# A cross-attention and recurrence network on one core: token loads behind the maxima, attended values packed by DMAs, GpSimd's sums behind two norms

## The chip, the cores and the metric

The kernel runs on one core of a Trainium2 chip. Engines of the core are TensorE (PE, with its weight loads apart as PEld), VectorE (DVE), ScalarE (ACT), GpSimd (POOL) and SyncE (SP, which here only issues DMAs). The metric is the device time in microseconds (us) of one execution; lower is better.

## The reference

Four layers stand behind one another. The input x has 4 batches of 256 tokens of 256 channels (1024 tokens in all), the context 4 batches of 512 tokens. The first layer is an attention of 16 heads of 16 channels, whose queries come from x and whose keys and values come from context and x together; its output goes through a projection, an RMS norm and an MLP:

```
q = latents @ q_w + q_b                       # latents = x
kv = concat([context, latents]) @ kv_w + kv_b
attn = softmax(where(mask, q . k / DH, -inf))
attn_out = (attn . v) @ out_w + out_b + residual
out = rmsnorm(attn_out, postnorm_w)
out = gelu(out @ mlp_w1 + mlp_b1) @ mlp_w2 + mlp_b2 + residual
```

Two recurrent layers (a token mix with a scan along the tokens, then a gated product) follow. The fourth layer has two attentions of 16 heads of 128 channels over the context and a last MLP; a layer norm stands ahead of each of the three:

```
x = x + cross_attention(layernorm(x), context)
x = x + cross_attention(layernorm(x), context)
x = x + gelu(layernorm(x) @ w_fc1 + b_fc1) @ w_fc2 + b_fc2
```

## The kernel before

Every engine has a program of its own, written by hand in the order in which it runs, and semaphores (`wait_ge`, `then_inc`) join them. All tensors stay in SBUF; one large region, ARENA, is laid out anew for each layer, so most operands are called `arena` in the profile.

The first attention goes by quads of four heads: 16 quads, numbered 4b to 4b+3 in batch b. Its order is a table of slots, one for each column score product (12 to a quad, `T_END` = 192 in all). At slot t TensorE runs `column_scores(t)` (L773, keys by queries), a row score product of a later quad (L757, L760), the products by the values that lag behind (`by_values`, L790), and what the table `SIDE` puts there: "C" makes keys and queries of a batch from the tokens, "V" its values (L711), "RK" and "RQ" spread keys and queries over rows, "M" transposes the row maxima of a quad, "B" spreads the softmax sums. Of these, "M" of quad q is at slot 12q-8, "B" at 12q+17, the last "V" unit of batch b+1 at 48b+33, and the first "C" unit of batch b+2 at 48b+45. Column scores of quad q begin at slot 12q.

A row maximum must stand in the queries as one more row before the column scores of its quad. DVE finds it, "M" transposes it, ScalarE copies it to a small tile (L1728), and SP moves it into the queries by two DMAs (`max_rows(q)`, L536, 2 KB each). SP also loads a batch's tokens (`load_tokens`, L518 and L519, 512 and 256 KB) into the tile HTOK, as soon as the values of the batch before have been made from it. SP takes its list in order: a DMA whose semaphore has not come holds all that is behind it. The list has, for b = 0 and 1, maxima 4b+1 and 4b+2, the wait for the last "V" unit of batch b+1, the tokens of batch b+2, then maxima 4b+3 and 4b+4.

The attended values of a quad come out of TensorE as four blocks of 32 rows, of which 16 hold a head's values, one their softmax sum. ScalarE copies them out, DVE takes the reciprocal (L1330), and POOL multiplies and adds the value bias (L2085, L2087) into AT, which has four groups of 128 rows with half of the rows empty. The output projection (L815) runs over these four groups for each of eight token tiles, with weights OW that are padded with zeros in the same way:

```
for g in range(G0):
    last = mm(PS[:, i % 4, 0:E], AT[:, g, i * P:(i + 1) * P], OW[:, g, :], start=g == 0, stop=g == G0 - 1)
```

DVE adds the residual (L1347), takes the norm's statistics (L1236, L1242), and normalises; TensorE transposes (L632) and runs the MLP (`mlp`, first product L645). Its weights W1 and W2 are the two DMAs L554 and L555; the next layer's weights (3 MB) are L552.

`norm` (DVE) is used four times: statistics, a small copy (L1250, layer norm only) for which ScalarE waits with the square root (L1684), then eight normalisations (L1256 for the RMS norm, L1258 for the three layer norms), each of which counts `n_hat` up by one. TensorE transposes the tiles, ScalarE copies them out and splits off a rounded part (L1869), and DVE subtracts that part (`rows_low`, L1496, both operands in SBUF) before the products begin. At the first layer norm POOL splits the weights of the second head (L1979, L1981); at the last it adds the bias of the last MLP to X (L2151, eight tiles), which DVE uses at the very end. Both follow the last addition to X.

Of the kernel before, what the change touches and what calls it, by code (L numbers as in the profile page):

```python
# [16 lines left out]
P = 128  # L17
B, T, E = 4, 256, 256
TC = 512
N = B * T  # L20
# [158 lines left out]
def build(nc, d, out, stop=9):  # L179
# [74 lines left out]
    AT = c0(G0 * N, "p (g n) -> p g n", g=G0)  # L254
    OW = c0(G0 * E, "p (g e) -> p g e", g=G0)
# [24 lines left out]
    PICK_RAW = AT.rearrange("p g n -> p (g n)")[:, 0:16 * P]  # L280
# [138 lines left out]
    p_mul, p_at, ld_max = sem("p_scaled"), sem("p_attn"), sem("ld_max_rows")  # L419
# [89 lines left out]
    with block:  # L509
# [3 lines left out]
        def _(sp):  # L513
# [23 lines left out]

            sp.wait_ge(p_side, PLACE["V", 0, 2] + 1)
            load_tokens(1)
            max_rows(0)  # L540
            for b in range(B):
                max_rows(4 * b + 1)
                max_rows(4 * b + 2)
                if b + 2 < B:

                    sp.wait_ge(p_side, PLACE["V", b + 1, 2] + 1)
                    load_tokens(b + 2)
                max_rows(4 * b + 3)
                if b + 1 < B:
                    max_rows(4 * b + 4)  # L550
            sp.wait_ge(p_side, PLACE["RQ", B - 1, HP0 - 1] + 1)
            sp.dma_start(RWA[:, :], d["rw1"]).then_inc(ld_rw[0], 16)  # L552
            sp.wait_ge(p_st, T_END)
            sp.dma_start(W1_0, d["w1_0"]).then_inc(ld_mlp[0], 16)  # L554
            sp.dma_start(W2_0, d["w2_0"]).then_inc(ld_mlp[0], 16)  # L555
# [65 lines left out]
        def _(pe):  # L621
# [58 lines left out]
            def perceiver():  # L680
# [128 lines left out]
                for i in range(NT):  # L809
                    if i % 2 == 0:  # L810
                        pe.wait_ge(p_at, 4 * (i // 2) + 4)
                    if i >= 4:
                        pe.wait_ge(p_x, i - 3)
                    for g in range(G0):
                        last = mm(PS[:, i % 4, 0:E], AT[:, g, i * P:(i + 1) * P], OW[:, g, :], start=g == 0, stop=g == G0 - 1)  # L815
                    last.then_inc(p_op, 1)
# [1159 lines left out]
        def _(pool):  # L1976
# [48 lines left out]
            def cross(a):  # L2025
# [31 lines left out]
                if a == 0:  # L2057
                    pool.wait_ge(r_x[1], 2 * NT)
                    for k in range(2):
                        split_projection(0, 1, 1, k, 5 + k)  # L2060
# [21 lines left out]
            for q in range(QUADS):  # L2082
                heads = AT[:, q % 4, (q // 4) * T:(q // 4 + 1) * T]
# [58 lines left out]
            if stop >= 3:  # L2142
# [6 lines left out]
                pool.wait_ge(a_x, 2 * NT)  # L2149
                for i in range(NT):  # L2150
                    ins = pool.tensor_tensor(XR3[:, i, :], X[:, i, :], BROW[:, 2, :], ALU.add)  # L2151
# [38 lines left out]
def layout(t):  # L2190
# [33 lines left out]
    a["ow"] = chan(heads(f["L0_xattn_out_w"].T).T)  # L2224
# [94 lines left out]
```

## Time and profile before

| what | value |
|---|---|
| three runs | 1969.43, 1970.26, 1971.28 us (median 1970.26) |
| profiled execution: its time, its span | 1970.21 us, 1968.4 us |
| busy share of PE, PEld, DVE, ACT, POOL | 91%, 70%, 72%, 48%, 28% |
| mean granted clock of TensorE | 0.966 of full speed (2.4 GHz; the lower level is 1.2 GHz, 0.50) |
| first attention with its output projection | to about 326 us |
| recurrent layers, then the two attentions and the last MLP | from about 357 us, from about 809 us |

An engine's busy share is an average over stages with different limits. In the rows, times count from the span's start; a row of the timeline gives start, duration, engine, line and operation, then in brackets how long the engine was idle before it and what ended that.

### The profile page before, as it was taken

Reading aid. Unit: us, or ns where it says so; the run is one execution under the profiler, and the core shown is the slowest. Engines: PE = TensorE matmul, PEld = TensorE weight load, DVE = VectorE, ACT = ScalarE, POOL = GpSimd, SP = SyncE. Lnnn points to the kernel's source line nnn. Section 1 sums busy time; section 2 is a strip of 40 time slices with the busy share of each in tenths; the row PEclk is TensorE's granted clock in tenths of the full one; section 3 lists DMA queues with packets and bytes.
Section 4 is the critical chain, followed back from the end, with each engine's and each line's share of the span. In section 5 each row is a group of like instructions: output and inputs, shape, how many; then the busy total and the mean of one; then the engine's idle time right before and its main releaser. Section 6 shows DMA issues by size and latency. Waiting matters only on the chain.

```text
span 1968.4 us, 31038 instructions
## 1 busy us (share of the span) xinstructions
PE 1791.2 (91%) x10160; PEld 1374.7 (70%) x10160; DVE 1418.1 (72%) x3152; ACT 952.0 (48%) x2055; POOL 549.7 (28%) x976
## 2 busy tenths in 40 slices
PE   6988998989887886799999999998999999999969
PEld 4555555634443443589888988896898889888858
DVE  6666772159967686578788887876787878887864
ACT  2544563131333233455555555554555555555542
POOL 3000001003311135043434343431434343434240
PEclk9999999989999998899999999998999999999989
DMA  3000002020200011000000000000000000000000
GB/s 141 6 11 17 1 2 107 14 93 0 86 0 0 0 44 62 14 15 18 21 15 21 8 21 13 21 9 14 9 23 15 21 9 21 19 16 8 24 22 22
DMA packets 18507, 48.42 MB, mean 25 GB/s; under 512 B 2292, under 2 KB 8823, under 8 KB 16631
## 3 DMA queue, kind: packets, MB, share of 16 engines
q1 hardware_dynamic: 18424, 47.34, 7.3%
q8 instruction: 49, 0.80, 0.2%
q14 instruction: 34, 0.28, 0.0%
HBM read 46.22 MB, written 1.05 MB: 24 GB/s over the span
## 4 chain that ended last, share of the span: by engine, by line
PE 51%; DVE 6%; ACT 3%; issue 3%; DVEq 0%; POOL 0%; ACTq 0%
PE psum L968 43%; PE psum L1094 5%; ACT arena L1892 1%; DVE small L1537 1%; DVE a_probs_low L1567 1%; DVE x_by_token L1562 1%; PE psum L632 1%; PE psum L1038 0%; PE psum L1174 0%; DVE small L1549 0%; PE psum L1210 0%; DVE small L1547 0%; PE psum L1059 0%; DVE small L1543 0%; DVE arena L1258 0%
## 5 line engine op out<-in xcount | busy, mean ns | idle before, releaser
L2031 POOL TENSOR_TENSOR arena<-arena,small 128x32 f32<-128x32 f32 x256 | 61.2, 239 | 679.0 <-DVE small L1549 679.0
L1892 ACT ACTIVATE arena<-psum,small 128x512 f32<-128x512 f32 x256 | 175.7, 686 | 111.4 <-DVE small L1543 108.0
L1567 DVE TENSOR_TENSOR a_probs_low<-psum,a_probs_high 128x512 fp32r<-128x512 f32 x256 | 176.1, 689 | 0.5 <-ACT a_probs_high L1901 0.5
L1537 DVE TENSOR_REDUCE small<-psum 128x1 f32<-128x512 f32 x256 | 174.5, 682 | 1.7 <-PE psum L968 1.7
L2032 POOL TENSOR_SCALAR arena<-arena,small 128x480 f32<-128x480 f32 x256 | 170.8, 667 | 0.0
L968 PE MATMUL psum<-a_probs_high,a_values_high 128*128 128x256 f32 x512 | 147.4, 288 | 20.5 <-DVE a_probs_low L1567 14.4
L1762 ACT ACTIVATE a_keys_high<-psum,arena 128x512 fp32r<-128x512 f32 x128 | 88.0, 688 | 154.6 <-PE psum L968 154.6
L2113 POOL TENSOR_TENSOR arena<-arena 128x512 f32<-128x512 f32 x64 | 80.1, 1253 | 286.0 <-DVE arena L1370 217.6
L1094 PE MATMUL psum<-selections,arena 128*128 128x128 f32 x1024 | 153.0, 272 | 0.5 <-POOL arena L2032 0.5
L1901 ACT ACTIVATE a_probs_high<-psum 128x512 fp32r<-128x512 f32 x256 | 151.4, 592 | 1.5
L968 PE MATMUL psum<-a_value_weights_high,ctx_high 128*128 128x256 f32 x512 | 145.5, 284 | 0.0
L968 PE MATMUL psum<-a_probs_high,a_values_low 128*128 128x256 f32 x512 | 144.6, 282 | 0.0
L968 PE MATMUL psum<-a_probs_low,a_values_high 128*128 128x256 f32 x512 | 144.2, 282 | 0.0
L968 PE MATMUL psum<-a_value_weights_high,ctx_low 128*128 128x256 f32 x512 | 144.1, 281 | 0.0
L968 PE MATMUL psum<-a_value_weights_low,ctx_high 128*128 128x256 f32 x512 | 143.8, 281 | 0.0
L1760 ACT ACTIVATE a_values_high<-psum 128x512 fp32r<-128x512 f32 x128 | 76.5, 598 | 136.8 <-PE psum L968 136.7
L1735 ACT ACTIVATE arena<-psum 128x512 f32<-128x512 f32 x192 | 108.5, 596 | 56.9 <-PE psum L773 53.6
L1094 PEld LDWEIGHTS psum<-selections,arena 128*128 128x128 f32 x1024 | 121.2, 140 | 14.2 <-POOL arena L2032 1.0
L1393 DVE SCALAR_TENSOR_TENSOR a_keys_low<-psum,arena,a_keys_high 128x512 fp32r<-128x512 f32 x128 | 95.7, 749 | 32.3 <-ACT a_keys_high L1762 32.1
L968 PEld LDWEIGHTS psum<-a_probs_high,a_values_high 128*128 128x128 f32 x512 | 96.6, 189 | 31.0 <-issue 28.4
L968 PE MATMUL psum<-a_keys_high,a_queries_high 128*128 128x512 f32 x256 | 108.3, 423 | 5.7 <-ACT arena L1892 3.4
L1555 DVE TENSOR_TENSOR a_heads_low<-psum,a_heads_high 128x256 fp32r<-128x256 f32 x128 | 54.3, 424 | 79.4 <-ACT a_heads_high L1897 79.4
(279 smaller groups left out, 5046.8 us busy)
## 6 DMA issues: line engine op xcount, KB each, us to landing
arena<-in_wp SPq DMA_DIRECT2D x32, 257.0 KB, 2.6
arena<-in_w SPq DMA_DIRECT2D x4, 1024.0 KB, 6.1
ctx_by_channel<-in_wqt SPq DMA_DIRECT2D x2, 2048.0 KB, 11.2
ctx_by_channel<-in_wof SPq DMA_DIRECT2D x2, 2048.0 KB, 8.4
arena<-in_wv SPq DMA_DIRECT2D x16, 256.0 KB, 2.7
arena<-in_wo SPq DMA_DIRECT2D x32, 128.0 KB, 2.0
rwkv_weights<-in_rw SPq DMA_DIRECT2D x1, 3040.0 KB, 9.8
arena<-in_rw SPq DMA_DIRECT2D x1, 3040.0 KB, 9.9
```

Of the source, the lines that this page charges most:

```text
L968: ins = mm(out, x[u], y[v], start=k == 0 and j == 0, stop=k == len(lhsTs) - 1 and j == len(PARTS) - 1)
L1094: ins = pe.transpose(PS[:, T_BANKS[n % 2], k * P:(k + 1) * P], P3[:, n % 4, k * P:(k + 1) * P], IDENT)
L1393: ins = dve.scalar_tensor_tensor(dst, bank, WB[p][:, WHICH[what]:WHICH[what] + 1], high.bitcast(F32), ALU.add, ALU.subtract)
L1537: dve.tensor_reduce(small(0, n, p), PS[:, n % 2, :], AX.X, ALU.max).then_inc(a_mx, 1)
L1567: dve.tensor_tensor(PT3[n // 2 % 2][1][:, :, cols], PS[:, T_BANKS[n % 2], :].rearrange("p (k n) -> p k n", k=KT3), PT3[n // 2 % 2][0][:, : ...
L1735: A(PT0[c % 4][:, r, :], PS[:, 4 + t % 2, :], ACT.Exp, scale=1.0 / D0).then_inc(p_exp, 1)
L1760: ins = A(dst, bank.rearrange("p (k n) -> p k n", k=2), ACT.Copy)
L1762: ins = A(dst, bank, ACT.Identity, bias=WB[p][:, WHICH[what]:WHICH[what] + 1])
L1892: A(P3[:, n % 4, :], PS[:, n % 2, :], ACT.Exp, bias=small(1, n, p), scale=SCALE3, accum_out=small(2, n, p)).then_inc(a_exp, 1)
L1901: A(PT3[n // 2 % 2][0][:, :, (n % 2) * P:(n % 2 + 1) * P], PS[:, T_BANKS[n % 2], :].rearrange("p (k n) -> p k n", k=KT3), ACT.Copy).then_i ...
L2032: pool.tensor_scalar(row[:, LEAD:], row[:, LEAD:], rec, 1.0, ALU.mult, ALU.mult).then_inc(a_p, 1)
L2113: pool.tensor_tensor(by_batch(H.RS[it % 2]), H.SE[it % 2][:, :, 0:T], by_batch(H.RC[:, ct, :]), ALU.mult).then_inc(r_rs[h], 1)
```

## The change

It has three parts.

First, SP's list in the first attention: the tokens of batch b+2 stand behind the maxima of quad 4b+3 instead of ahead of them.

Second, POOL writes a quad's products into a ring of eight slots, AQ, still in blocks of 32 rows, and SP copies the 16 rows of each head into a packed AT of two groups (`pack(q)`: four DMAs of 16 x 256 elements, 16 KB each, from SBUF to SBUF). `pack(q)` waits for POOL's product of quad q and for the landing of the packing before it. Packing q-3 stands behind the maxima of quad q; the last three stand among the loads of the next weights. POOL waits, from quad 8 on, for the packing of the quad eight before. The output projection waits for packings instead of POOL's products, and runs over two groups instead of four; OW is 256 KB instead of 512 KB. AQ, AT and OW together take 512 columns less of ARENA.

Third, POOL waits for `n_hat` before two pieces of its work: the split of the second head's weights waits for all eight normalisations of the first layer norm, the addition of the last bias for those of the last norm.

```diff
-    AT = c0(G0 * N, "p (g n) -> p g n", g=G0)
-    OW = c0(G0 * E, "p (g e) -> p g e", g=G0)
+    AQ = c0(8 * T, "p (k n) -> p k n", k=8)
+    AT = c0(CT * N, "p (g n) -> p g n", g=CT)
+    OW = c0(CT * E, "p (g e) -> p g e", g=CT)
...
+            def pack(q):
+                sp.wait_ge(p_at, q + 1)
+                if q:
+                    sp.wait_ge(ld_at, 64 * q)
+                m, cols = q % 4, slice(q // 4 * T, (q // 4 + 1) * T)
+                for j in range(4):
+                    to = (m % 2) * 4 * D0 + j * D0
+                    sp.dma_start(AT[to:to + D0, m // 2, cols], AQ[R0 * j:R0 * j + D0, q % 8, :]).then_inc(ld_at, 16)
...
-            for b in range(B):
-                max_rows(4 * b + 1)
-                max_rows(4 * b + 2)
-                if b + 2 < B:
-                    sp.wait_ge(p_side, PLACE["V", b + 1, 2] + 1)
-                    load_tokens(b + 2)
-                max_rows(4 * b + 3)
-                if b + 1 < B:
-                    max_rows(4 * b + 4)
+            for q in range(1, QUADS):
+                max_rows(q)
+                if q >= 3:
+                    pack(q - 3)
+                if q % 4 == 3 and q // 4 + 2 < B:
+                    sp.wait_ge(p_side, PLACE["V", q // 4 + 1, 2] + 1)
+                    load_tokens(q // 4 + 2)
             sp.wait_ge(p_side, PLACE["RQ", B - 1, HP0 - 1] + 1)
             sp.dma_start(RWA[:, :], d["rw1"]).then_inc(ld_rw[0], 16)
+            pack(QUADS - 3)
+            pack(QUADS - 2)
             sp.wait_ge(p_st, T_END)
             sp.dma_start(W1_0, d["w1_0"]).then_inc(ld_mlp[0], 16)
+            pack(QUADS - 1)
             sp.dma_start(W2_0, d["w2_0"]).then_inc(ld_mlp[0], 16)
...
                     if i % 2 == 0:
-                        pe.wait_ge(p_at, 4 * (i // 2) + 4)
+                        pe.wait_ge(ld_at, 16 * 4 * (4 * (i // 2) + 4))
                     if i >= 4:
                         pe.wait_ge(p_x, i - 3)
-                    for g in range(G0):
-                        last = mm(PS[:, i % 4, 0:E], AT[:, g, i * P:(i + 1) * P], OW[:, g, :], start=g == 0, stop=g == G0 - 1)
+                    for g in range(CT):
+                        last = mm(PS[:, i % 4, 0:E], AT[:, g, i * P:(i + 1) * P], OW[:, g, :], start=g == 0, stop=g == CT - 1)
...
                 if a == 0:
                     pool.wait_ge(r_x[1], 2 * NT)
+                    pool.wait_ge(n_hat, 2 * NT)
                     for k in range(2):
                         split_projection(0, 1, 1, k, 5 + k)
...
-                heads = AT[:, q % 4, (q // 4) * T:(q // 4 + 1) * T]
+                heads = AQ[:, q % 8, :]
+                if q >= 8:
+                    pool.wait_ge(ld_at, 16 * 4 * (q - 7))
                 pool.wait_ge(p_side_dve, DONE[PLACE["B", q, 0]][1])
...
                 pool.wait_ge(a_x, 2 * NT)
+                pool.wait_ge(n_hat, 4 * NT)
                 for i in range(NT):
                     ins = pool.tensor_tensor(XR3[:, i, :], X[:, i, :], BROW[:, 2, :], ALU.add)
```

On SP, from the maxima of quad 2 on, the list before reads as follows (`p_max_rows0` and `p_max_rows1` are the two copies of the small tile; `in_ctxT` and `in_xT` are the tokens of a batch).

```order
L536 DMA p_queries_53<-p_max_rows0_54 1x4x128 [waits p_side_act]
L536 DMA p_queries_53<-p_max_rows0_54 1x4x128
L518 DMA rwkv1_weights<-in_ctxT 128x2x512 [waits p_side]
L519 DMA rwkv1_weights<-in_xT 128x2x256
L536 DMA p_queries_53<-p_max_rows1_55 1x4x128 [waits p_side_act]
L536 DMA p_queries_53<-p_max_rows1_55 1x4x128
L536 DMA p_queries_53<-p_max_rows0_54 1x4x128 [waits p_side_act]
L536 DMA p_queries_53<-p_max_rows0_54 1x4x128
```

In the changed kernel the same place reads:

```order
L538 DMA p_queries_53<-p_max_rows0_54 1x4x128 [waits p_side_act]
L538 DMA p_queries_53<-p_max_rows0_54 1x4x128
L538 DMA p_queries_53<-p_max_rows1_55 1x4x128 [waits p_side_act]
L538 DMA p_queries_53<-p_max_rows1_55 1x4x128
L549 DMA arena<-arena 16x256 [waits p_attn]
L549 DMA arena<-arena 16x256 x3
L520 DMA rwkv1_weights<-in_ctxT 128x2x512 [waits p_side]
L521 DMA rwkv1_weights<-in_xT 128x2x256
L538 DMA p_queries_53<-p_max_rows0_54 1x4x128 [waits p_side_act]
L538 DMA p_queries_53<-p_max_rows0_54 1x4x128
L549 DMA arena<-arena 16x256 [waits ld_packed,p_attn]
L549 DMA arena<-arena 16x256 x3
```

The tokens of batch 2 have moved behind the maxima of quad 3 and behind packing 0 (four issues of 16 x 256); packing 1 stands behind the maxima of quad 4.

At the end of the first attention SP's list before has the maxima of quad 15, the next layer's weights, W1 and W2 of the MLP and the weights after those.

```order
L536 DMA p_queries_53<-p_max_rows1_55 1x4x128 [waits p_side_act]
L536 DMA p_queries_53<-p_max_rows1_55 1x4x128
L552 DMA rwkv1_weights<-in_rw1 128x6080 [waits p_side]
L554 DMA arena<-in_w1_0 128x2048 [waits p_col_scores]
L555 DMA arena<-in_w2_0 128x2048
L559 DMA arena<-in_rw2 128x6080 [waits mlp_x]
```

In the changed kernel, from the packing behind the maxima of quad 15 on:

```order
L549 DMA arena<-arena 16x256 [waits ld_packed,p_attn]
L549 DMA arena<-arena 16x256 x3
L564 DMA rwkv1_weights<-in_rw1 128x6080 [waits p_side]
L549 DMA arena<-arena 16x256 [waits ld_packed,p_attn]
L549 DMA arena<-arena 16x256 x3
L549 DMA arena<-arena 16x256 [waits ld_packed,p_attn]
L549 DMA arena<-arena 16x256 x3
L568 DMA arena<-in_w1_0 128x2048 [waits p_col_scores]
L549 DMA arena<-arena 16x256 [waits ld_packed,p_attn]
L549 DMA arena<-arena 16x256 x3
L570 DMA arena<-in_w2_0 128x2048
L574 DMA arena<-in_rw2 128x6080 [waits mlp_x]
```

Packing 12 now stands ahead of the next layer's weights (`in_rw1`), 13 and 14 between these and W1, and 15 between W1 and W2.

On TensorE the output projection before reads (one row for a tile's first product, one for the others of two tiles or one):

```order
L815 MATMUL psum<-arena 128x256 [waits p_attn,p_rowmax,ld_l0]
L815 MATMUL psum<-arena 128x256 x7
L815 MATMUL psum<-arena 128x256 [waits p_attn]
L815 MATMUL psum<-arena 128x256 x7
L815 MATMUL psum<-arena 128x256 [waits p_x,p_attn]
L815 MATMUL psum<-arena 128x256 x3
L815 MATMUL psum<-arena 128x256 [waits p_x]
L815 MATMUL psum<-arena 128x256 x3
L815 MATMUL psum<-arena 128x256 [waits p_x,p_attn]
L815 MATMUL psum<-arena 128x256 x3
L815 MATMUL psum<-arena 128x256 [waits p_x]
L815 MATMUL psum<-arena 128x256 x3
```

In the changed kernel:

```order
L830 MATMUL psum<-arena 128x256 [waits ld_packed,p_rowmax,ld_l0]
L830 MATMUL psum<-arena 128x256 x3
L830 MATMUL psum<-arena 128x256 [waits ld_packed]
L830 MATMUL psum<-arena 128x256 x3
L830 MATMUL psum<-arena 128x256 [waits p_x,ld_packed]
L830 MATMUL psum<-arena 128x256
L830 MATMUL psum<-arena 128x256 [waits p_x]
L830 MATMUL psum<-arena 128x256
L830 MATMUL psum<-arena 128x256 [waits p_x,ld_packed]
L830 MATMUL psum<-arena 128x256
L830 MATMUL psum<-arena 128x256 [waits p_x]
L830 MATMUL psum<-arena 128x256
```

Each of the eight tiles has lost two of its four products, and every second tile waits for packings (`ld_packed`) where it waited for POOL's products (`p_attn`). The lists of DVE and ScalarE are the same in both kernels.

## Rows read from the trace of the kernel before

**Rows 1.** The page's first line: span of the profiled execution.

```profile
span 1968.4 us, 31038 instructions
```

**Rows 2.** Timeline, SP and PE at the second token load, 172 to 178 us.

```profile
172.53 0.60 SPq L518 DMA_DIRECT2D rwkv_weights<-in_ctxT  x1
...
173.83 1.31 SPq L536 DMA_DIRECT2D p_queries<-p_max_rows  x2
...
177.47 0.79 PE L773 MATMUL psum<-p_queries,p_keys 128*128 128x512 f32 x1 [3.48 <-DMA p_queries<-p_max_rows]
```

**Rows 3.** Busy time by stretch: PE, PEld, DVE, ACT, POOL, then clock, DMA.

```profile
90.66:113.48 22.82, 17.61 (x105) 11.08 (x106) 11.75 (x15) 9.19 (x17) 1.21 (x2) 0.85 0.12 36
...
167.33:189.08 21.75, 17.20 (x105) 10.83 (x106) 11.76 (x15) 9.19 (x17) 1.21 (x2) 0.84 0.11 37
...
242.93:258.77 15.84, 14.77 (x105) 9.48 (x105) 11.76 (x15) 8.97 (x17) 1.21 (x2) 1.00 0.01 2
```

**Rows 4.** Busy time of the stretch right after the wait of rows 2.

```profile
177.40:180.00 2.60, 2.53 (x12) 1.36 (x12) 0.84 (x1) 1.02 (x2) 0.00 (x0) 0.50 0.00 0
```

**Rows 5.** Timeline of the seam from the first attention to its MLP.

```profile
295.70 0.44 SPq L552 DMA_DIRECT2D rwkv_weights<-in_rw  x1
...
310.16 0.43 SPq L555 DMA_DIRECT2D arena<-in_w  x1
...
312.23 13.98 PE L815 MATMUL psum<-arena 128*128 128x256 f32 x64
...
315.09 0.48 POOL L2087 TENSOR_SCALAR arena<-arena,channel_vectors 128x256 f32<-128x256 f32 x1
...
326.24 0.42 DVE L1347 TENSOR_TENSOR x_by_token<-psum,ctx_by_channel 128x256 f32<-128x256 f32 x1 [0.97 <-PE psum L815]
...
334.03 18.26 PE L645 MATMUL psum<-arena 128*128 128x512 f32 x42 [0.87 <-ACT arena L1693]
```

**Rows 6.** DMA issues of the whole span: count, KB each, us to landing.

```profile
arena<-in_w SPq DMA_DIRECT2D x4, 1024.0 KB, 6.1
...
arena<-in_wo SPq DMA_DIRECT2D x32, 128.0 KB, 2.0
rwkv_weights<-in_rw SPq DMA_DIRECT2D x1, 3040.0 KB, 9.8
```

**Rows 7.** Timeline of the last norm: POOL and DVE.

```profile
1906.45 5.64 POOL L2151 TENSOR_TENSOR arena<-x_by_token,row_vectors 128x256 f32<-128x256 f32 x8 [0.52 <-DVE x_by_token L1656]
...
1907.81 0.75 DVE L1250 TENSOR_SCALAR small<-mean_var 128x8 f32<-128x8 f32 x1
...
1909.18 4.36 DVE L1258 TENSOR_SCALAR arena<-x_by_token,mean_var,token_rstd 128x256 f32<-128x256 f32 x8
...
1916.70 2.50 DVE L1496 TENSOR_TENSOR a_rows_low<-arena,a_rows_high 128x512 fp32r<-128x512 f32 x4 [3.16 <-ACT a_rows_high L1869]
```

**Rows 8.** Timeline of the middle layer norm, at which POOL has no work.

```profile
1363.90 0.17 DVE L1250 TENSOR_SCALAR small<-mean_var 128x8 f32<-128x8 f32 x1
...
1364.68 2.68 DVE L1258 TENSOR_SCALAR arena<-x_by_token,mean_var,token_rstd 128x256 f32<-128x256 f32 x8
...
1370.52 2.50 DVE L1496 TENSOR_TENSOR a_rows_low<-arena,a_rows_high 128x512 fp32r<-128x512 f32 x4 [3.16 <-ACT a_rows_high L1869]
```

**Rows 9.** The recurrence's scan on DVE: ns shortest, median, longest of 64.

```profile
L1370 DVE TENSOR_TENSOR_SCAN arena<-arena x64: 1220/1230/2134, 439.5 to 756.1; 128x514 f32<-128x514 f32 x64
```

**Rows 10.** Timeline, one such scan and POOL's product that starts with it.

```profile
480.37 1.09 POOL L2113 TENSOR_TENSOR arena<-arena 128x512 f32<-128x512 f32 x1 [4.31 <-PE psum L948]
480.41 2.13 DVE L1370 TENSOR_TENSOR_SCAN arena<-arena 128x514 f32<-128x514 f32 x1
```

**Rows 11.** Timeline of the first layer norm.

```profile
812.73 1.28 ACT L1684 ACT_TABLE_LOAD   x1
...
814.60 2.68 DVE L1258 TENSOR_SCALAR arena<-x_by_token,mean_var,token_rstd 128x256 f32<-128x256 f32 x8
...
835.38 0.24 POOL L2031 TENSOR_TENSOR arena<-arena,small 128x32 f32<-128x32 f32 x1 [23.05 <-DVE small L1549]
```

More of the change, by code:

```diff
@@ L279, in build @@
     HTOK = RWA[:, 2 * CT * (KEYS0 + T):2 * CT * (KEYS0 + T) + CT * KEYS0].rearrange("p (c n) -> p c n", c=CT)
-    PICK_RAW = AT.rearrange("p g n -> p (g n)")[:, 0:16 * P]
+    PICK_RAW = AQ.rearrange("p k n -> p (k n)")[:, 0:16 * P]
     cm = Carve()
@@ L418, in build @@
     p_st, p_exp, p_av, p_ave = sem("p_col_scores"), sem("p_exp"), sem("p_av"), sem("p_av_out")
-    p_mul, p_at, ld_max = sem("p_scaled"), sem("p_attn"), sem("ld_max_rows")
+    p_mul, p_at, ld_at, ld_max = sem("p_scaled"), sem("p_attn"), sem("ld_packed"), sem("ld_max_rows")
     side_done = {"act": p_side_act, "dve": p_side_dve}
@@ L2223, in layout @@
     a["rows01"] = np.ascontiguousarray(ctx[:, 0:2].reshape(B, 2, CT, P).transpose(3, 2, 0, 1))
-    a["ow"] = chan(heads(f["L0_xattn_out_w"].T).T)
+    a["ow"] = chan(f["L0_xattn_out_w"])
     a["w1_0"], a["w2_0"] = chan(f["L0_xattn_mlp_w1"]), chan(f["L0_xattn_mlp_w2"])
```

## The prediction

> **What bounds the kernel now.** I read the page first. The span is 1968.4 us [rows 1]; the profiled execution took 1970.21 us, so 1.8 us lie around the span, and the median of the three runs shown (1970.26 us) is the same within 0.05 us. TensorE is busy nine tenths of the span (the table above), so a gain has to come out of a stretch in which TensorE waits for something else, or out of products that go away. Most of the span belongs to the last two attentions, which the change touches only at their edges. So I read, in this order, the timeline of SP and PE in the first attention, the busy times between like points of it, the timeline of the seam from the first attention to its MLP, and the timelines of the three norms at which DVE normalises eight token tiles.
>
> In the first attention the reader is to see one wait, which occurs twice. SP issues the tokens of a batch (in the second case those of batch 3, L518 and L519) at 172.53 us, only then the maxima of quad 7 (L536, two issues from 173.83), and TensorE's first column scores of that quad (L773) start at 177.47 after 3.48 us without work [rows 2]. SP was not busy before that: its token load waited for a TensorE unit of slot 48b+33, while the maxima had left ScalarE around slot 48b+28 and were wanted at slot 48b+36. The price is more than the wait. Between POOL's products of three like pairs of quads TensorE runs the same 105 products: 22.82 us and 21.75 us in batches 0 and 1, 15.84 us in batch 2, which loads no tokens [rows 3]. The idle time does not explain all of that. The clock does the rest: right after the wait TensorE is granted 0.50, its lower level of 1.2 GHz [rows 4], and its products take longer for some microseconds.
>
> **Part 1, tokens behind the next maxima.** The maxima of quad 4b+3 now leave SP some eight slots before they are wanted, then come four packing issues, then the tokens. An issue took 0.44 us (the weights, L552) [rows 5] to 0.65 us (the maxima, 1.31 for two) [rows 2], so the four are 1.8 to 2.6 us. The tokens go out where they went before, since they wait for the same TensorE unit, and are wanted twelve slots later, about a quad's 15.84 us [rows 3]. In the second case everything issued with them had landed 4.94 us after their issue (172.53 to 177.47) [rows 2]. So nothing replaces the wait. The gain is (22.82 - 15.84) + (21.75 - 15.84) = 12.9 us. Its low bound is the idle time alone, 2 x 3.48 = 7.0 us; I take 12.9, because the third stretch is the same work without the load and therefore without the slow clock.
>
> **Part 2, sixteen packings of four small DMAs.** SP gets 1.8 to 2.6 us per quad beside the 1.3 us of the maxima, in a quad of 12 slots; packing q-3 waits for a product which POOL finished about nine slots before the maxima of quad q are ready, and for a landing a whole quad old. POOL's ninth product and those after it wait for a packing eight quads back. I cost both at nothing: idle SP time hides them. Without that cover each microsecond by which a packing holds SP beyond a quad's 15.84 us would reach the next maxima, and TensorE's column scores behind them.
>
> **Part 3, the seam.** The output projection (L815) is 64 records in 13.98 us from 312.23, so 0.218 us each [rows 5]. Half of them go: a tile takes 0.87 us instead of 1.75, and tiles 0 to 5 are done at 317.5. Tiles 6 and 7 now wait for the last packing instead of for POOL. POOL ends its last product at 315.09 + 0.48 = 315.57 [rows 5]. Three issues of 0.44 to 0.65 us precede the last DMA's issue: 316.9 to 317.5. From issue to landing, 128 KB of weights took 2.0 us [rows 6]; the second DMA of the maxima, which like these goes from SBUF to SBUF, was issued at about 174.5 and released TensorE at 177.47, so 3.0 us with the tokens ahead of it [rows 2]. So the packing lands between 318.9 and 320.5; I take 319.8, nearer to the maxima because they are the same kind of copy. The last two tiles then take 1.75 us at the full clock and 3.5 us at half of it, if the clock is down after the pause as it was after the wait [rows 4]; I take 2.6. TensorE ends at 322.4 instead of 326.21: a gain of 3.8 us, with bounds 5.6 (318.9 + 1.75) and 2.2 (320.5 + 3.5). DVE follows as before, its last addition starting right at TensorE's end (326.24) [rows 5].
>
> Two things stand in SP's queue there. The weights of the next layer (L552, issued at 295.70, landed 9.8 us later) [rows 5, 6] now have a packing ahead of them and packings 13 and 14 behind, so packing 13 lands at about 308, packing 14 at about 312: both before POOL's 315.57. And W2 of the MLP (L555) moves from 310.16 behind the last packing, to about 318; with 6.1 us [rows 6] it lands at 324, and the MLP's first product, at 334.03 before [rows 5], would want it at 330.2. That cover is 6 us; nothing is charged.
>
> **Part 4, POOL's residual behind the last norm.** Before the last MLP POOL's eight additions (L2151, 5.64 us from 1906.45) lie beside DVE's norm. There a tensor_scalar on 8 columns (L1250) takes 0.75 us, and from the first of the eight normalisations (L1258, 4.36 us) to the first subtraction behind ScalarE (L1496) it is 1916.70 - 1909.18 = 7.52 us [rows 7]. In the middle norm, where POOL is idle, the same are 0.17 us, 2.68 us and 1370.52 - 1364.68 = 5.84 us [rows 8]. All of this is on the path, as the products behind wait for the subtractions: 0.58 + 1.68 = 2.26 us are to be had. But the additions then run from about 1911.3 to 1916.9, and the subtractions, now from 1914.4, have two SBUF operands each. A DVE scan with two SBUF operands took 2.13 us when a POOL product started with it, against a median of 1.23 [rows 9, 10]: 0.9 us lost. Two subtractions precede the first product, so up to 1.8 us come back; an addition of POOL is only 0.70 us long and a subtraction meets it somewhere within, so I take 0.4 each. That leaves 1.5 us, with bounds 0.5 and 2.3.
>
> The Trainium skill (page "SBUF — State Buffer", section "Who interferes with whom") says that a DVE instruction with two SBUF inputs contends with a GpSimd instruction that reads SBUF, and that the one issued second fully blocks until the other is done. By that rule alone the two subtractions wait one addition each at most, and the term would be 2.26 - 1.41 = 0.85 us. The scan beside POOL's product [rows 10] agrees with it; no run here has these two instructions side by side.
>
> **Part 5, weights behind the first of the three norms, and the smaller load.** POOL's split of the second head's weights moves from before 812.73 to behind 814.60 + 2.68 = 817.3. The norm does not get shorter, for ScalarE's table load there (812.73 to 814.01) is what DVE waits for [rows 11]. POOL is next wanted at 835.38 [rows 11], 18 us later, and the second head's products start after that; nothing is charged. The output weights' load falls from 512 to 256 KB in a row of loads long before their use: nothing.
>
> **Sum.** 12.9 + 3.8 + 1.5 = 18.2 us. 1970.2 - 18.2 = **1952.0 us**. From the bounds the forecast's own range is 1949.5 (12.9 + 5.6 + 2.3) to 1960.5 (7.0 + 2.2 + 0.5); its upper part rests on the idle time alone and I hold it unlikely above 1955.
>
> **Rivals.** (a) The seam gives nothing. The last packing lands only at 323.0 or later, since the chain of packings 13 to 15 stands behind 3 MB of weights in SP's queue and each waits for the one before. For it: that order, and 9.8 us for the weights [rows 6]. Against it: 3 us between packing 14 and POOL's last product. Then 1970.2 - 12.9 - 1.5 = 1955.8 us. Chance 0.13.
>
> (b) The change moves the wait rather than ends it: the tokens, queued behind the packing, come late to the next batch's first unit, or the maxima land late for another reason, at each batch as in [rows 2]. One half of part 1 is then lost: 1952.0 + 6.5 = 1958.5 us. Against it, twelve slots of cover. Chance 0.09.
>
> (c) Slower. The small copies hold SP: a packing waits for its predecessor's landing while the next maxima stand behind it in SP's queue. It decides from the point where four issues and a landing take longer than a quad leaves, about 14 us (15.84 - 1.3), and in the last quads less. With 2.5 us lost in each of the 13 quads that have a packing ahead of their scores: 1952.0 + 32.5 = 1984.5 us. Against it: 3 us landing of the maxima [rows 2]. Chance 0.04.
>
> (d) Neither wait nor port hurts at the seam and at the last norm: 1949.5 us, the forecast's low end.
>
> **How the numbers follow.** Forecast with (d) 0.74, (a) 0.13, (b) 0.09, (c) 0.04. The predicted time is the forecast's, 1952.0. The range goes from 1949 up to 1957, which takes in (a) and leaves (b), (c) and the thin upper part of the forecast out. Within 0.2% of 1970.26 (3.9 us, about what a measurement of this kernel can tell from no change) are 1966 to 1974, where no case lies; I leave 0.02 for it. Faster 0.94, slower 0.04.
>
> **What would show it.** Right: no wait of TensorE's column scores for the maxima; the first two of the three stretches near 15.9 us; half as many records in the output projection, with a pause before its last quarter until about 320 on the old time axis; L1250 at 0.17 us and eight normalisations in 2.7 us before the last MLP, with four subtractions that take more than the 2.50 us of before [rows 7] while POOL adds. Wrong: a new wait for packed values longer than 5 us, column scores that wait for a DMA in every quad, or the clock at 0.50 in stretches of the first attention in which it was at 1.00.

## The result and the profile after

The changed kernel took 1953.61 us in the median of four runs (1953.25 to 1955.93), the kernel before 1970.77 us beside it (four runs, 1969.43 to 1972.24). The ratio is 0.9915, with a 95% interval of 0.9898 to 0.9932: faster by 13 to 20 us. Forecast were 1952.0 us, in 1949 to 1957. The profiled execution is the longest of the four, 1955.93 us, and that matters below. Its page begins:

```profile
span 1954.1 us, 31062 instructions
PE 1779.9 (91%) x10128; PEld 1365.2 (70%) x10128; DVE 1416.8 (73%) x3152; ACT 952.8 (49%) x2055; POOL 552.8 (28%) x976
```

**Tokens and maxima.** SP's timeline at the second of the two places, which answers to [rows 2]. The maxima of quad 7 go out at 157.81 and the packing behind them; the tokens wait for TensorE's unit until 166.29. No column score (L788) of this kernel waits for a DMA any more.

```profile
157.81 1.28 SPq L538 DMA_DIRECT2D p_queries<-p_max_rows  x2
159.19 2.44 SPq L549 DMA_DIRECT2D arena<-arena  x4
166.29 0.61 SPq L520 DMA_DIRECT2D rwkv_weights<-in_ctxT  x1
166.94 0.61 SPq L521 DMA_DIRECT2D rwkv_weights<-in_xT  x1
```

The three like stretches between POOL's products, in the columns of [rows 3] (PE, PEld, DVE, ACT, POOL, clock, DMA share, GB/s). All three are 15.84 us with the same 14.77 us of products at full clock; the first two move 54 GB/s of tokens meanwhile, the third 5.

```profile
91.42:107.26 15.84, 14.77 (x105) 9.48 (x106) 11.75 (x15) 8.98 (x17) 1.21 (x2) 1.00 0.18 54
161.09:176.93 15.84, 14.77 (x105) 9.48 (x106) 11.75 (x15) 8.98 (x17) 1.22 (x3) 1.00 0.18 55
230.84:246.68 15.84, 14.77 (x105) 9.48 (x109) 11.75 (x15) 8.98 (x17) 1.21 (x2) 1.00 0.02 5
```

**The seam**, which answers to [rows 5]. Tiles 0 to 5 are 24 records now. POOL ends its last product at 303.82; the four issues of the last packing take 2.40 us and its landing releases TensorE at 307.49, after 2.08 us without work. Then the last two tiles take 3.64 us, with 0.53 of the clock granted.

```profile
300.06 5.34 PE L830 MATMUL psum<-arena 128*128 128x256 f32 x24
...
302.51 0.73 POOL L2105 TENSOR_TENSOR arena<-arena 128x256 f32<-128x256 f32 x1 [6.69 <-DVE arena L1345]
303.34 0.48 POOL L2107 TENSOR_SCALAR arena<-arena,channel_vectors 128x256 f32<-128x256 f32 x1
303.85 2.40 SPq L549 DMA_DIRECT2D arena<-arena  x4
307.49 3.64 PE L830 MATMUL psum<-arena 128*128 128x256 f32 x8 [2.08 <-DMA arena<-arena]
```

**The last norm**, which answers to [rows 7]: 0.17 us and 2.68 us, as in the norm without work on POOL [rows 8]. POOL's additions now start in the gap behind them and lie beside the four subtractions, which take 4.39 us instead of 2.50.

```profile
1895.87 0.17 DVE L1265 TENSOR_SCALAR small<-mean_var 128x8 f32<-128x8 f32 x1
1896.66 2.68 DVE L1273 TENSOR_SCALAR arena<-x_by_token,mean_var,token_rstd 128x256 f32<-128x256 f32 x8
1899.48 6.87 POOL L2172 TENSOR_TENSOR arena<-x_by_token,row_vectors 128x256 f32<-128x256 f32 x8 [5.48 <-DVE arena L1273]
1902.49 4.39 DVE L1511 TENSOR_TENSOR a_rows_low<-arena,a_rows_high 128x512 fp32r<-128x512 f32 x4 [3.16 <-ACT a_rows_high L1884]
1904.77 0.48 PE L983 MATMUL psum<-a_rows_high,mlp_weights_high 128*128 128x512 f32 x1 [3.64 <-DVE a_rows_low L1511]
```

**The first norm**, which answers to [rows 11]: the table load still ends last ahead of the normalisations, and POOL's split (L1994 and after) has moved behind them.

```profile
797.03 1.28 ACT L1699 ACT_TABLE_LOAD   x1
798.90 2.67 DVE L1273 TENSOR_SCALAR arena<-x_by_token,mean_var,token_rstd 128x256 f32<-128x256 f32 x8
801.71 0.19 POOL L2003 TENSOR_TENSOR arena<-arena,one 128x2 f32<-128x2 f32 x1 [28.43 <-issue]
```

**Where the time went, stage by stage.** The table gives, for one profiled execution of each kernel (t1 to t11 are the experiments below), the differences between the starts of like instructions, in us: POOL's first product of the first attention; from it to the last; from there to DVE's first scan of the recurrence; to the small copy of the first layer norm (L1250 before, L1265 after); to that of the middle one; to the aggregation of the last (L1242, L1257); to TensorE's first product of the last MLP; to DVE's last addition. "Order", "pack" and "POOL" say which of the change's parts the kernel has.

| kernel | has | first product | 16 quads | to scan | to norm 1 | to norm 2 | to norm 3 | to product | to end |
|---|---|---|---|---|---|---|---|---|---|
| before | none | 73.10 | 241.17 | 125.22 | 371.20 | 553.21 | 543.24 | 11.00 | 47.74 |
| changed | all | 73.85 | 228.66 | 121.92 | 370.57 | 555.77 | 544.43 | 9.57 | 46.82 |
| changed, again (t9) | all | 73.78 | 228.68 | 121.86 | 371.17 | 553.28 | 543.20 | 9.57 | 46.84 |
| t1 | order | 71.30 | 228.33 | 125.48 | 370.73 | 555.40 | 545.98 | 11.01 | 46.81 |
| t2 | pack | 74.30 | 239.31 | 121.71 | 371.12 | 553.01 | 543.20 | 11.00 | 47.85 |
| t3 | POOL | 73.82 | 238.89 | 125.29 | 371.21 | 553.05 | 543.19 | 9.57 | 46.82 |
| t4 | order, pack | 73.91 | 228.66 | 121.54 | 370.26 | 555.72 | 544.24 | 11.01 | 47.95 |
| t5 | all, tail unpacked | 74.16 | 228.71 | 120.70 | 370.53 | 555.55 | 544.14 | 9.56 | 47.23 |
| t6 | all, additions later | 74.50 | 228.73 | 121.83 | 371.16 | 553.17 | 543.21 | 8.74 | 46.82 |
| t7 | t5 and t6 | 73.27 | 228.65 | 120.72 | 370.53 | 555.55 | 544.27 | 8.73 | 47.55 |
| t8 | all, two queues | 74.12 | 228.73 | 121.15 | 370.48 | 555.68 | 544.21 | 9.56 | 47.13 |
| t10 | t7, busy decoders | 73.29 | 228.68 | 120.62 | 371.20 | 553.00 | 545.47 | 7.94 | 45.31 |
| t11 | t10, busy seam | 73.40 | 228.67 | 117.98 | 373.60 | 553.38 | 543.37 | 9.17 | 45.29 |

The columns that the change touches (16 quads, to scan, to product) repeat within 0.4 us in all kernels that have the same part (t10 and t11 apart, which add work there); only the quads of the old order do not. The two columns of the decoders (to norm 2 and to norm 3) mostly take one of two forms, some 2.5 us and 1 us apart.

### The profile page after: what moved, and what is told of

It reads as the page before. It is cut to its first block, busy times and chain, and to the rows that moved or that the text cites. A ratio compares the mean times of both kernels' runs of the same rounds, so it can differ in the third digit from the quotient of the medians.

```text
span 1954.1 us, 31062 instructions
## 1 busy us (share of the span) xinstructions
PE 1779.9 (91%) x10128; PEld 1365.2 (70%) x10128; DVE 1416.8 (73%) x3152; ACT 952.8 (49%) x2055; POOL 552.8 (28%) x976
## 4 chain that ended last, share of the span: by engine, by line
PE 51%; DVE 6%; ACT 3%; issue 3%; DVEq 0%; ACTq 0%
PE psum L983 43%; PE psum L1109 5%; ACT arena L1907 1%; DVE small L1552 1%; DVE a_probs_low L1582 1%; DVE x_by_token L1577 1%; PE psum L647 1%; PE psum L1053 0%; PE psum L1225 0%; DVE small L1564 0%; DVE small L1558 0%; DVE small L1562 0%; PE psum L1074 0%; ACT small L1908 0%; ACT a_heads_high L1912 0%
```

## Experiments

My theory from the two profiles: the token order is worth 12.5 us, the packing some 3 us at the seam, POOL's additions 1.4 us, the weights nothing, and 3.7 us of it are given back in the decoders (553.21 to 555.77 and 543.24 to 544.43), where TensorE's clock falls at another moment. The rivals stand in each expectation.

**One part alone, and all but one.** In t1 the two lines change places in SP's list of the kernel before:

```
+                max_rows(4 * b + 3)
                 if b + 2 < B:
                     sp.wait_ge(p_side, PLACE["V", b + 1, 2] + 1)
                     load_tokens(b + 2)
-                max_rows(4 * b + 3)
```

> The kernel before with one edit: in SP's list the maxima of quads 3 and 7 stand ahead of the token loads that stood ahead of them. My theory: this is the whole of the first part, wait and slow clock together, so 12.9 us are gained (1970.8 to about 1957.9), and the first two of the three like stretches between POOL's products take 15.84 us. Rival A: only the idle time of TensorE comes back, 7.0 us (about 1963.8), and the rest of what the changed kernel gained there comes with the packings. Rival B: the tokens, now later in SP's queue, are late for the next batch and half of it is lost, about 1964.3.

Measured: 1960.06 us against 1970.24 (ratio 0.9947, 0.9930 to 0.9964). The two stretches, same columns as above:

```profile
88.87:104.74 15.87, 14.80 (x105) 9.49 (x106) 11.76 (x15) 8.97 (x17) 1.21 (x3) 1.00 0.18 51
158.57:174.42 15.85, 14.78 (x105) 9.49 (x106) 11.76 (x15) 8.97 (x17) 1.21 (x2) 1.00 0.17 51
```

The order alone brings the 16 quads to 228.33 us: wait and slow clock go together, and the packings add nothing to it. Rivals A and B fall. The median is 2 us above the theory's; in the profiled execution the time goes to the decoders, with 555.40 and 545.98 us.

In t2 the changed kernel gets the old token order back and loses POOL's two waits:

```
+                if q % 4 == 3 and q // 4 + 2 < B:
+                    sp.wait_ge(p_side, PLACE["V", q // 4 + 1, 2] + 1)
+                    load_tokens(q // 4 + 2)
                 max_rows(q)
                 if q >= 3:
                     pack(q - 3)
-                if q % 4 == 3 and q // 4 + 2 < B:
-                    sp.wait_ge(p_side, PLACE["V", q // 4 + 1, 2] + 1)
-                    load_tokens(q // 4 + 2)
...
-                    pool.wait_ge(n_hat, 2 * NT)
-                pool.wait_ge(n_hat, 4 * NT)
```

> The changed kernel with the token order of before and without POOL's two waits behind the norms, so the packings and the two-group output projection alone. My theory: about 3.0 us are gained (1970.8 to about 1967.8): 3.3 us between POOL's last product and the end of the output projection, less 0.35 us that the last quad takes longer; the two waits of 3.5 us for the maxima stay. Rival: the four issues of a packing, standing in SP's queue between the maxima and the tokens, cost in the loop what the projection gains, about 1970.8 or more.

Measured: 1967.09 us against 1970.24 (0.9981, 0.9970 to 0.9992), 3.15 us as the theory has it. The first like stretch and the seam of t2:

```profile
91.88:113.09 21.21, 16.37 (x105) 10.37 (x106) 11.75 (x15) 9.17 (x17) 1.20 (x2) 0.92 0.14 42
```

```profile
314.94 2.40 SPq L549 DMA_DIRECT2D arena<-arena  x4
318.58 1.99 PE L830 MATMUL psum<-arena 128*128 128x256 f32 x8 [2.08 <-DMA arena<-arena]
```

Two things are to be seen. The waits are there (3.79 and 3.65 us), but with a shorter slow clock: 21.21 us here where before had 22.82 [rows 3], clock 0.92 against 0.85. And the last two tiles, behind the same pause of 2.08 us, take 1.99 us with a granted clock of 1.00 where the changed kernel took 3.64 with 0.53.

t3 adds only POOL's two waits to the kernel before, t4 takes only these two out of the changed kernel:

```
                     pool.wait_ge(r_x[1], 2 * NT)
+                    pool.wait_ge(n_hat, 2 * NT)
...
                 pool.wait_ge(a_x, 2 * NT)
+                pool.wait_ge(n_hat, 4 * NT)
```

> The kernel before with POOL's two waits behind the norms and nothing else. My theory: about 1.4 us from the last norm and nothing from the first, 1970.8 to about 1969.4; in the last norm the tensor_scalar on 8 columns 0.17 us, the eight normalisations 2.68 us, and the four subtractions about 4.4 instead of 2.5 us because POOL's additions now lie beside them. Rival A: the subtractions give back all that the normalisations win, 1970.8. Rival B: TensorE's clock falls at another moment of the norms and decides alone, anything within 2 us of 1970.8 with the same DVE rows as in the theory.

> The changed kernel without POOL's two waits behind the norms (POOL's additions and weights stand beside the norms as before the change). My theory: the last norm gets its contention back, 1.4 us longer than the changed kernel, about 1955.0; the rows of the last norm as before the change (0.75 us and 4.36 us), those of the first norm the same with either. Rival: the waits are worth nothing since the subtractions lose what the normalisations win, about 1953.6.

Measured: t3 1969.79 us against 1970.24 (1.000, 0.999 to 1.001), t4 1956.34 (0.9922, 0.9907 to 0.9938). By time alone neither tells; 23 runs of the kernel before beside them went from 1965.97 to 1974.85. The traces tell: from the aggregation to the first product 11.00 and 11.01 us in the four kernels without the wait (before, t1, t2, t4), 9.57 in t3 as in the changed kernel. The rows of t3:

```profile
1906.91 2.68 DVE L1258 TENSOR_SCALAR arena<-x_by_token,mean_var,token_rstd 128x256 f32<-128x256 f32 x8
1909.73 6.86 POOL L2153 TENSOR_TENSOR arena<-x_by_token,row_vectors 128x256 f32<-128x256 f32 x8 [5.47 <-DVE arena L1258]
1912.75 4.39 DVE L1496 TENSOR_TENSOR a_rows_low<-arena,a_rows_high 128x512 fp32r<-128x512 f32 x4 [3.17 <-ACT a_rows_high L1869]
```

So the part is worth 1.43 us at the first product, and rival A falls. Rival B stays open for the whole time: the interval of t3 holds a gain of 1.4 us and none. At the first norm it is 3.90 to 3.91 us from L1250 to the first normalisation with the split ahead or behind: nothing, as forecast.

**What is left of the seam.** In t5 the values of the last two quads are not packed. TensorE reads POOL's two slots directly, with the output weights of these quads a second time in the unpacked layout:

```
-            pack(QUADS - 2)
...
-            pack(QUADS - 1)
...
+                for g in range(2):
+                    pe.wait_ge(p_at, QUADS - 1 + g)
+                    for k in range(2):
+                        last = mm(PS[:, 2 + k, 0:E], AQ[:, 6 + g, k * P:(k + 1) * P], OWT[:, g, :], start=False, stop=g == 1)
```

> The changed kernel, but the values of the last two quads are not packed: the last two token tiles multiply the packed group of quads 12 and 13 and then the two slots of quads 14 and 15 as POOL leaves them (output weights of these two quads loaded a second time in the unpacked layout, 256 KB), so TensorE has no landing to wait for. My theory: the wait for the last packing's landing is what is left of the seam, so TensorE goes through without a pause, four products more (12 records instead of 8 in the last two tiles, 0.218 us each): from POOL's last product to the MLP's first product about 12.8 us instead of 14.2 to 16.5, a gain of 1.5 us where TensorE's clock held in the changed kernel's tail and 3.1 us where it fell. Rival: the seam is bound by DVE's additions and norm behind the projection, so the earlier end of TensorE brings nothing, 14.2 us or more.

In t8 two of the last four copies go out by ScalarE's queue:

```
-            pack(QUADS - 1)
+            pack(QUADS - 1, range(2))
...
+                for j in range(2, 4):
+                    act.dma_start(AT[4 * D0 + j * D0:4 * D0 + (j + 1) * D0, 1, N - T:N], AQ[R0 * j:R0 * j + D0, 7, :]).then_inc(ld_at, 16)
```

> The changed kernel, but two of the last packing's four copies are issued by ScalarE instead of SP. My theory: the four issues of 0.60 us are one behind the other on SP, and the landing comes 1.8 us after the last of them; two by two the landing and TensorE's last two tiles come 1.2 us earlier, from POOL's last product to the MLP's first product 13.0 to 15.3 us instead of 14.2 to 16.5. Rival: the landing is what takes the time, not the issues, and nothing changes.

Measured: t5 1951.30 us (0.9898, 0.9883 to 0.9913), t8 1954.25 (0.9909, 0.9894 to 0.9924), against 1970.88. The seam of t5, where TensorE goes from tile to tile without a pause, and of t8:

```profile
305.60 1.03 PE L833 MATMUL psum<-arena 128*128 128x256 f32 x4
306.46 1.89 PE L837 MATMUL psum<-arena 128*128 128x256 f32 x8
...
315.83 2.90 PE L659 MATMUL psum<-arena 128*128 128x512 f32 x3 [0.87 <-ACT arena L1716]
```

```profile
304.18 1.14 SPq L549 DMA_DIRECT2D arena<-arena  x2
304.18 1.42 ACTq L1770 DMA_DIRECT2D arena<-arena  x2
307.14 1.99 PE L830 MATMUL psum<-arena 128*128 128x256 f32 x8 [1.40 <-DMA arena<-arena]
```

From POOL's last product (302.87, 302.85) the MLP's first product starts after 12.96 us in t5 and 13.53 in t8; 14.65 in t4, 16.46 in the changed kernel, 19.76 before. In t5 that is what its theory gave. In t8 the landing came 0.69 us earlier and not 1.2 (4.29 us after POOL's last product started, against 4.98); the rest of what t8 has ahead of t4 is in the transposes of the norm (3.16 us against 3.58). By the first scan less is left: 120.70 and 121.15 us against 121.54 to 121.92 in the five executions with the packed tail (changed, t9, t2, t4, t6). The slow last tiles of the changed kernel, 1.65 us longer than in t2, cost 0.1 to 0.4 us by then. Where the clock did not fall in the tail, it is low for longer behind it. These are the first microseconds of the MLP, in the changed kernel with its slow tail and in t4 with the fast one:

```profile
319.00:331.00 12.00, 12.00 (x28) 5.37 (x29) 0.00 (x0) 5.25 (x7) 0.00 (x0) 1.00 0.00 1
```

```profile
317.20:330.00 12.80, 12.78 (x26) 5.67 (x27) 0.00 (x0) 5.10 (x7) 0.00 (x0) 0.86 0.00 1
```

By whole time neither t5 nor t8 can be told from the changed kernel (0.9898 to 0.9932), as the intervals overlap.

**POOL's additions later still.** In t6 they wait for the subtractions, in t7 the edits of t5 and t6 stand together:

```
-                pool.wait_ge(n_hat, 4 * NT)
+                pool.wait_ge(a_hs, 4)
```

> The changed kernel, but POOL's additions before the last MLP wait for DVE's four subtractions instead of for the last of its eight normalisations. My theory: the subtractions then take 2.50 us for four instead of 4.39, and from DVE's mean and variance to TensorE's first product of the MLP it is about 8.7 us (11.00 before, 9.57 in the changed kernel), 0.8 us gained. Rival: the additions now lie beside the splitting of the hidden values on DVE, and what is gained at the first product is lost by the end of the MLP, so 0.

> The last two experiments in one kernel. My theory: their gains add, 2.3 to 3.9 us below the changed kernel, about 1950.5. Rival: one of them moves TensorE's falls of the clock so that nothing adds, about 1953.6.

Measured: t6 1951.98 us (0.9905, 0.9890 to 0.9920), t7 1953.55 (0.9907, 0.9892 to 0.9921). The last norm of t6:

```profile
1894.06 2.67 DVE L1273 TENSOR_SCALAR arena<-x_by_token,mean_var,token_rstd 128x256 f32<-128x256 f32 x8
1899.89 2.50 DVE L1511 TENSOR_TENSOR a_rows_low<-arena,a_rows_high 128x512 fp32r<-128x512 f32 x4 [3.16 <-ACT a_rows_high L1884]
1902.54 6.84 POOL L2172 TENSOR_TENSOR arena<-x_by_token,row_vectors 128x256 f32<-128x256 f32 x8 [11.13 <-DVE a_rows_low L1511]
```

The subtractions are back at 2.50 us, the first product comes 8.74 us after the aggregation (theory 8.7), and the MLP is no longer for it (46.82 us to the end, as in the changed kernel). In t7 both gains stand in the trace (120.72, 8.73), while its decoders take the longer form (555.55, 544.27). By whole time neither t6 nor t7 can be told from the changed kernel, and t7's median is the one that its rival gave, not its theory's 1950.5.

**Where the clock falls.** t9 is the changed kernel once more.

> The changed kernel as it is, a second time, on the chip of the next two kernels. My theory: the stages that the change touches repeat (the sixteen quads 228.7 us from POOL's first product to its last, mean and variance of the last norm to the first product 9.57 us), and what differs from one execution to the next is where the clock falls: the seam 14.6 or 16.4 us with the MLP behind it 1.1 us longer or shorter, the first decoder 536.7 or 538.9 us. Rival: the 2.2 us in the first decoder belong to the changed kernel and come every time.

Measured: 1954.87 us (0.9921, 0.9907 to 0.9934), and its profiled execution 1952.72 with a span of 1950.9 us, 3.2 us shorter than the first. Busy times, first of the changed kernel's first profile, then of t9: the end of the recurrence, and the end of the first decoder.

```profile
770.00:780.00 10.00, 5.09 (x28) 3.83 (x29) 9.15 (x15) 4.05 (x7) 3.12 (x5) 1.00 0.01 2
1335.00:1340.00 5.00, 3.24 (x21) 2.40 (x20) 1.89 (x4) 0.83 (x3) 0.00 (x0) 0.85 0.00 0
1340.00:1345.00 5.00, 4.33 (x11) 3.15 (x10) 1.20 (x4) 2.04 (x3) 0.00 (x0) 0.50 0.00 0
```

```profile
770.00:780.00 10.00, 7.15 (x27) 5.64 (x27) 8.64 (x15) 4.19 (x7) 2.96 (x5) 0.66 0.01 2
1335.00:1340.00 5.00, 2.90 (x22) 2.18 (x20) 1.89 (x4) 1.24 (x4) 0.00 (x0) 1.00 0.00 0
1340.00:1345.00 5.00, 4.61 (x14) 3.73 (x15) 2.92 (x9) 1.62 (x2) 0.00 (x0) 0.68 0.00 0
```

In t9 the clock falls once more in 770 to 780 (0.66 granted, against 1.00), which costs 0.6 us of the way to norm 1, and later at the end of the first decoder; there 2.5 us are won. The kernel before, t2, t3 and t6 are of this form, t1, t4, t5, t7 and t8 of the other. In all thirteen profiles the two go together: the seven with that fall at the end of the recurrence take 553.0 to 553.4 us to norm 2, the six without it 555.4 to 555.8. So the rival falls: the 2.2 us do not come every time with the changed kernel. The Trainium skill (page "TensorE: Matmul & The Clock Gate", section "What's actually happening" in Part 1) says that the hardware monitor behind the clock is not reset when a kernel starts, so that the place of the change varies from run to run; these two profiles of one kernel agree in that the clock falls in 770 to 780 us in one (0.66) and not in the other (1.00). What picks one of the two forms is not shown by any run here. That the new token order makes the longer one likelier is not excluded: the three profiles with the old order all have the shorter form, and of the eight with the new order up to t9 six have the longer.

In t10 TensorE multiplies constants while it waits at the end of the decoders, results that nothing reads; t11 does so at the seam too:

```
+            def keep_busy(bank, n):
+                for _ in range(n):
+                    mm(PS[:, bank, :], IDENT, SEL[:, 16:20, :].rearrange("p k n -> p (k n)"), start=True, stop=True)
```

> The kernel with unpacked tail and late additions, and products of constants that nothing reads, to keep TensorE busy where it waits at the end of the two decoders: two ahead of its wait for the last accumulation, one ahead of the bias products, four ahead of the transposes of the two norms behind them and three ahead of the last MLP (each 128x512, some 0.43 us). My theory: TensorE's clock falls there because it waits; busy, it falls later or not at all, and up to 2 us each come back at the middle norm and at the start of the last MLP, 1.5 to 4 us below the same kernel without them. Rival: the clock falls anyway, and the products at half the clock stand in the way of the transposes, 0 to 2 us slower.

> The same with five such products ahead of the transposes of the first MLP's norm, at the seam, in the 3.4 us in which TensorE waits for DVE there. My theory: the fall of the clock that came at the seam or just behind it goes, and seam and MLP together take 490 us or less instead of 491.2. Rival: it falls behind the products, and the two together stay at 491 or more.

Measured, beside t9 and 1971.13 us of before: t10 1949.90 us (0.9886, 0.9870 to 0.9901), t11 1946.67 (0.9875, 0.9860 to 0.9890). t11 has the lowest median of the study, 8.2 us below the changed kernel beside it, with intervals that don't touch. Between t10 and t11 the intervals overlap. Such a product is two records, 0.9 us, not the 0.43 that I had written. The seam in t7, which has the tail of t5, and in t11, from 305 to 318 us:

```profile
305.00:318.00 13.00, 8.69 (x32) 5.50 (x31) 5.72 (x26) 4.15 (x6) 0.55 (x3) 0.80 0.00 1
```

```profile
305.00:318.00 13.00, 11.72 (x46) 7.06 (x45) 5.87 (x26) 4.70 (x7) 0.72 (x4) 1.00 0.01 3
```

The clock holds, and the first scan comes 2.64 us earlier than in t10 (117.98 against 120.62). But the recurrence gives back 2.40 (373.60 against 371.20): seam and MLP together, to norm 1, stay at 491.6 us, and my expectation of 490 or less fails; it came out as the rival had it. In the last MLP the gain stays: 45.3 us from its first product to the end, instead of 46.8 to 48.0. Its first 10 us in t7 and in t10:

```profile
1901.70:1911.70 10.00, 9.98 (x33) 7.99 (x34) 6.62 (x10) 4.58 (x7) 6.40 (x8) 0.75 0.00 1
```

```profile
1900.20:1910.20 10.00, 10.00 (x43) 8.09 (x44) 8.59 (x11) 5.58 (x8) 7.50 (x8) 1.00 0.01 2
```

At the end of the first decoder the clock is higher too (0.91 granted from 1336 to 1356 us in t10, 0.57 in t7), but the 553.00 us to the middle norm are no fewer than in the shorter form without such products. Of t10's theory the last MLP is shown, the middle norm is not.

## Why the prediction was right or wrong, step by step

**Tokens: right in mechanism, and the size depends on the execution.** Forecast -12.9; the 16 quads went from 241.17 to 228.66 us, -12.5, with the last quad 0.33 us longer in it. That the stretches came down to 15.84 us, and not by the idle time alone, was shown with t1. But 22.82 and 21.75 us were those of one execution: in t2 and t3 the old order took 239.31 and 238.89 us for the quads, so against kernels with the same packing and the new order (t4 for t2, t1 for t3) the edit is worth 10.6 to 10.7 us. That 12.9 came so near is in part luck of the execution that was read. The low bound was also read short: it takes 3.48 us twice, but the first wait was 4.14, so the idle time alone is 7.6 us and not 7.0.

```profile
101.47 0.80 PE L773 MATMUL psum<-p_queries,p_keys 128*128 128x512 f32 x1 [4.14 <-DMA p_queries<-p_max_rows]
```

**Packings in the loop: forecast 0.** Sixteen of them cost 0.33 us, all in the last quad (228.66 against 228.33 in t1). There DVE's first additions (301.94) now start ahead of POOL's last product, which starts 0.4 us later behind its reciprocal than before; that the additions hold it up was only argued.

**Seam: mechanism right, term mis-sized.** The landing came 4.98 us after POOL's last product started, 319.25 on the old axis, inside the 318.9 to 320.5. The step that failed is the price of the last two tiles, 2.6 us between 1.75 and 3.5: they took 3.64 in the changed kernel and in t9 3.68, above the upper bound, with 0.53 and 0.54 of the clock granted, and 1.99 in t2 and t4, with 1.00. Worth -3.3 at the first scan instead of -3.8, -3.0 with the last quad's 0.33. What I had not seen is that it hardly matters by the first scan which of the two it was.

**POOL's additions: right to the first product.** Forecast -1.5, measured -1.43 to the first product. The two subtractions ahead of it lost 0.84 us (forecast 0.8). The rule quoted in the prediction (the Trainium skill, page "SBUF — State Buffer", section "Who interferes with whom") made the term 0.85 us, with a full addition lost per subtraction as the most. The measurement decides: the longest subtraction took 1.21 us against 0.69, so 0.53 lost of an addition's 0.72, and the additions beside them grew too, from 0.72 to 1.18 us each. Both sides lose by turns, as the rule has it; a full addition was not lost. That the wait sat one stage too early was not in the prediction: t6 brings the other 0.83.

**Weights behind the first norm: 0, right.** Rivals (a) to (c) did not come: the last packing landed at 319.25 on the old axis, no column score waited for a DMA, and the quads kept their time beside the packings (228.66 us against 228.33).

**The sum.** -12.5, -3.3 and -1.4 make -17.2, and t9's execution is 17.5 us below that of before (1952.72 against 1970.21), so the sum is near where the clock falls as before. From the quads of t2 and t3 it would be -15.3. The median is 1.6 us above the forecast. What failed is that stages untouched by the change were taken to keep their time: in the first profile the decoders gave back 3.7 us, and 1955.93 us lies where I had written "unlikely above 1955".

## What to carry to other kernels

A transfer that waits for late work must not stand in a queue ahead of one that is ready and wanted soon; look for the stall and for the slow products behind it, and price both by a like stretch without them. Price one part by the time between two like instructions around it, not by the whole kernel's time, when the clock can fall elsewhere: here one kernel's two profiles differ by 3.2 us and their touched stages by 0.1. Where engines meet at a norm, put the side work behind the last operand that the path waits for, not behind the first.

## What the runs showed of the hardware that I had not expected

- At the seam and in the recurrence a fall of the clock moved rather than vanished. A tail at the lower level (3.64 us against 1.99) cost 0.1 to 0.4 us by the next stage, and t11, which kept the clock through the seam, gave 2.40 of 2.64 us back in the recurrence.
- With products that nobody reads, put where TensorE waits, the kernel ran 5.0 us (t10) and 8.2 us (t11) below the changed kernel beside it. The edits of t7 are in that too: against t7's ratio (0.9892 to 0.9921) t10's interval overlaps, and t11's (0.9860 to 0.9890) lies just below. What the traces show is the last MLP, with the clock at 1.00 in its first 10 us and 1.5 us less to the end than in any kernel without them.
- POOL's first product starts between 71.30 and 74.50 us, without order between the kernels: the start alone moves an execution by up to 3.2 us. The first loads are only part of that: in t1 and t6, which have the two ends of the range, they release TensorE at 8.45 and 9.16 us.
